# Masks read ahead of the stacks, staged writes from two engines, a normalisation moved to ScalarE, and transposing transfers in a last stage

## The edit

In the attention stage the mask rows of a pair are read before its stacks; of the three staged writes ScalarE issues one and SyncE two, two of the three as soon as the high part is there; the second normalisation runs on ScalarE, with a shift that GpSimd computes. In the last stage the rows are split into two bf16 parts before they are turned, written to memory and read back turned by the transfers, two groups ahead; ScalarE issues the output store. In the diff, words in angle brackets stand for unchanged or shortened code.

```diff
--- the attention stage, SyncE
+    SECOND, LOW = (1, 2), (2, 1)
+    def image(which, at, i):
+        return K.stacked[which, bass.ds(at.pair, 1), :, i * DH:(i + 1) * DH, :].rearrange(
+            "o t d (b x) -> (o d b) t x", x=2 * PT)
+    def staged(part):
+        return stg[:, part].rearrange("p m k -> p (m k)")
             def write_stage(s, which, at):
+                sp.wait_ge(sh, s + 5)
+                sp.dma_start(image(which, at, SECOND[which]), staged(0)).then_inc(wrote_second, 16)
                 sp.wait_ge(sl, s + 5)
-                for i, part in enumerate(((0, 0, 1), (0, 1, 0))[which]):
-                    to = K.stacked[which, bass.ds(at.pair, 1), :, i * DH:(i + 1) * DH, :]
-                    sp.dma_start(to.rearrange("o t d (b x) -> (o d b) t x", x=2 * PT),
-                                 stg[:, part].rearrange("p m k -> p (m k)")).then_inc(wrote, 16)
+                sp.dma_start(image(which, at, LOW[which]), staged(1)).then_inc(wrote_low, 16)
...
+            def read_masks(at):
+                if not first(at.pair, 2):
+                    sp.wait_ge(stmm, 4 * at.pair - 4)
+                sp.dma_start(kst[ROWS:ROWS + 65:64, at.buf, :, :], <mask_rows of the pair>).then_inc(stl[at.buf], 16)
+
             def read_stacks(s, at):
-                sp.wait_ge(wrote, 16 * WRITES * (s + 4))
-                if not first(at.pair, 2):
-                    sp.wait_ge(stmm, 4 * at.pair - 4)
+                sp.wait_ge(wrote_first, 16 * (s + 4))
+                sp.wait_ge(wrote_second, 16 * (s + 4))
+                sp.wait_ge(wrote_low, 16 * (s + 4))
                 for which, stack in enumerate((qst, kst)):
                     <two reads of 192 KB>
-                sp.dma_start(kst[ROWS:ROWS + 65:64, at.buf, :, :], <mask_rows of the pair>).then_inc(stl[at.buf], 16)
...
                 if r % 2 == 0 and inside(s + 2, n):
+                    read_masks(Batch(r, j, 2))
                     read_stacks(s, Batch(r, j, 2))
--- the attention stage, GpSimd, after(b): one more operation behind rs2
+                pool.tensor_scalar(sh2[:, :], mv2[:, 0:1], rs2[:, 0:1], -1.0, ALU.mult, ALU.mult).then_inc(sh2s, 1)
--- the attention stage, ScalarE
+            def normalise_out(b):            # in the slot: after inputs_high, before t_out
+                act.wait_ge(sh2s, b + 1)
+                if not first(b, 1):
+                    act.wait_ge(ttm, b)
+                act.activation(t[:, :], row(b), ACT.Identity, bias=sh2[:, 0:1], scale=rs2[:, 0:1]).then_inc(ts, 1)
+            def write_first(s, which, at):   # in the slot: after project_high, before normalise_in
+                act.wait_ge(sh, s + 5)
+                act.dma_start(image(which, at, 0), staged(0)).then_inc(wrote_first, 16)
             def project_high(s, which):
-                    act.wait_ge(wrote, 16 * WRITES * (s + 4))
+                    act.wait_ge(wrote_first, 16 * (s + 4))
+                    act.wait_ge(wrote_second, 16 * (s + 4))
--- the attention stage, VectorE
             def residual(b):
-                    dve.wait_ge(ts, b)
-            def normalise_out(b):
-                dve.wait_ge(rs2s, b + 1)
-                if not first(b, 1):
-                    dve.wait_ge(ttm, b)
-                dve.tensor_scalar(t[:, :], row(b), mv2[:, 0:1], rs2[:, 0:1], ALU.subtract, ALU.mult).then_inc(ts, 1)
             def project_low(s, which):
+                    dve.wait_ge(wrote_low, 16 * (s + 4))
--- the last stage, TensorE
-            def turn(q, c):
-                <waits>
-                for s in range(SC):
-                    mm = pe.transpose(tbank[:, s * P:(s + 1) * P], xh[:, s, c * P:(c + 1) * P], K.ident[:, :])
-                mm.then_inc(tmm, 1)
             def hidden(q, p, h, f):
                 if f == 0:
-                    pe.wait_ge(tl, DC * (q + 1))
+                    pe.wait_ge(turned[p], 64 * (h + 1))
...
-                    if f in (2, 4) and not last(q, nq, 1):
-                        turn(q + 1, (f - 2) // 2)
--- the last stage, ScalarE
-            def high(q, p, c):
-                act.activation(xT[:, p, 0, c, :], tbank[:, :], ACT.Copy).then_inc(th, 1)
+            def high(q):
+                act.wait_ge(xhs, q + 1)
+                if not first(q, 1):
+                    act.wait_ge(kept, 16 * q)
+                act.activation(xp[:, :, 0, :], xh[:, :, :], ACT.Copy).then_inc(th, 1)
+            def store(q):
+                act.wait_ge(o3, SC * q + SC)
+                act.dma_start(outv[bass.ds(q, 1)].rearrange("a p s d -> p (a s) d"), osb[:, :, :]).then_inc(stored, 16)
...
-                    if f in (3, 5) and not last(q, nq, 1):
-                        high(q + 1, 1 - p, (f - 3) // 2)
+                    if f == 4 and not last(q, nq, 2):
+                        high(q + 2)
+                    if f == 4 and not first(q, 2):
+                        store(q - 2)
                     chunk(q, f)
--- the last stage, GpSimd: deviation(q + 2) now ahead of deviation2(q - 1)
--- the last stage, SyncE
-            with sp.Fori(0, nq) as q:
-                sp.wait_ge(o3, SC * q + SC)
-                sp.dma_start(outv[bass.ds(q, 1)].rearrange("a p s d -> p (a s) d"), osb[:, :, :]).then_inc(stored, 16)
+            def keep(q):
+                sp.wait_ge(th, q + 1)
+                sp.wait_ge(tl, q + 1)
+                sp.dma_start(K.parts[bass.ds(q * G, G), :].rearrange("(s p) d -> p s d", p=P),
+                             xp[:, :, :, :].rearrange("p s a d -> p s (a d)")).then_inc(kept, 16)
+            def turn(q, p):
+                sp.wait_ge(kept, 16 * (q + 1))
+                if not first(q, 2):
+                    sp.wait_ge(hmm, (q - 1) * FC)
+                for part in range(2):
+                    for c in range(DC):
+                        at = part * D + c * P
+                        sp.dma_start(xT[:, p, part, c, :], K.parts[bass.ds(q * G, G), at:at + P], transpose=True
+                                     ).then_inc(turned[p], 16)
+            keep(0)
+            turn(0, 0)
+            keep(1)
+            for q, p, h in steps(sp, nq):
+                if not last(q, nq, 1):
+                    turn(q + 1, 1 - p)
+                if not last(q, nq, 2):
+                    keep(q + 2)
--- the last stage, VectorE
-            def low_part(q, p, c):
-                dve.tensor_tensor(xT[:, p, 1, c, :], tbank[:, :], xT[:, p, 0, c, :], ALU.subtract).then_inc(tl, 1)
+            def low_part(q):
+                dve.wait_ge(th, q + 1)
+                if not first(q, 1):
+                    dve.wait_ge(kept, 16 * q)
+                dve.tensor_tensor(xp[:, :, 1, :], xh[:, :, :], xp[:, :, 0, :], ALU.subtract).then_inc(tl, 1)
...
-                    if f == 0 and not last(q, nq, 1):
-                        normalise(q + 1)
-                    if f in (3, 5) and not last(q, nq, 1):
-                        low_part(q + 1, 1 - p, (f - 3) // 2)
-                    if f == 5 and not last(q, nq, 2):
-                        stats(q + 2)
+                    if f == 0 and not last(q, nq, 2):
+                        stats(q + 2)
+                    if f == 3 and not last(q, nq, 2):
+                        normalise(q + 2)
+                    if f == 5 and not last(q, nq, 2):
+                        low_part(q + 2)
```

More of the change, by code:

```diff
@@ L357, in cross_attention @@
     mv1, mv2, ve1, ve2 = sb("mv1", [P, 2]), sb("mv2", [P, 2]), sb("ve1", [P, 1]), sb("ve2", [P, 1])
-    rs1, sh1, rs2 = sb("rs1", [P, 1]), sb("sh1", [P, 1]), sb("rs2", [P, 1])
+    rs1, sh1, rs2, sh2 = sb("rs1", [P, 1]), sb("sh1", [P, 1]), sb("rs2", [P, 1]), sb("sh2", [P, 1])
     ld = [sem("ld0"), sem("ld1")]
@@ L362, in cross_attention @@
     negd = [sem("neg0"), sem("neg1")]
-    zeroed, wrote = sem("zeroed"), sem("stage_written")
+    zeroed = sem("zeroed")
+    wrote_first, wrote_second, wrote_low = sem("high_written"), sem("high_written_again"), sem("low_written")
     bn1, mv1s, ve1s, rs1s, sh1s, xhs = (sem(x) for x in ("bn1", "mv1", "ve1", "rs1", "shift1", "xhat"))
@@ L369, in cross_attention @@
     ymm, xress, bn2, mv2s, ve2s, rs2s, ln2s = (sem(x) for x in ("y_mm", "xres", "bn2", "mv2", "ve2", "rs2", "ln2"))
+    sh2s = sem("shift2")
     ts, ttm, tts, lgm, lgs = (sem(x) for x in ("t", "tT_mm", "tT", "logit_mm", "logit"))
-    WRITES, READS, NEGS = 3, 5, 3
+    READS, NEGS = 5, 3
     def row(b):
@@ L388, in write_stage, with read_stacks @@
             def write_stage(s, which, at):
+                sp.wait_ge(sh, s + 5)
+                sp.sem_inc(K.passed, 1)
+                sp.dma_start(image(which, at, SECOND[which]), staged(0)).then_inc(wrote_second, 16)
                 sp.wait_ge(sl, s + 5)
-                for i, part in enumerate(((0, 0, 1), (0, 1, 0))[which]):
-                    to = K.stacked[which, bass.ds(at.pair, 1), :, i * DH:(i + 1) * DH, :]
-                    sp.dma_start(to.rearrange("o t d (b x) -> (o d b) t x", x=2 * PT),
```

(129 more changed lines are left out.)

## What the kernel has to compute

```python
# x: (128, 128, 256); ctx: (128, 128, 256)
x = x + tanh(g_xattn[0]) * cross_attention(layernorm(x), ctx, ctx, mask, ...)   # 16 heads of 16, softmax
x = x + tanh(g_ffn[0])   * routed_ffn(layernorm(x), ...)                        # 8 experts, capacity 2560 rows
x = x + tanh(g_xattn[1]) * delayed_values(layernorm(x), ctx, ctx, ...)          # correlation, top 9 delays
x = x + tanh(g_ffn[1])   * ternary_ffn(layernorm(x), ...)

def cross_attention(Q, K, V, mask, ...):
    q, k, v = split_heads(Q @ Wq.T + bq), split_heads(K @ Wk.T + bk), split_heads(V @ Wv.T + bv)
    scores = einsum('bhqd,bhkd->bhqk', q, k) / sqrt(16)
    scores = where(mask == 0, -1e9, scores)
    return join_heads(einsum('bhqk,bhkd->bhqd', softmax(scores), v)) @ Wo.T + bo

def ternary_ffn(x, W_fc, ln_w, ln_b, W_proj):
    h = gelu(einsum('btd,hd->bth', x, absmean(W_fc)), approximate=False)      # 256 -> 1024
    return einsum('bth,dh->btd', layernorm(h, ln_w, ln_b), absmean(W_proj))   # 1024 -> 256
```

## Baseline

| what | value |
|---|---|
| median of the timed runs | 3646.55 us |
| profiled execution, its own time | 3666.31 us |
| its span in the profile | 3664.7 us |
| TensorE busy over the span | 3061.6 us (84%) |
| VectorE busy over the span | 2371.3 us (65%) |
| ScalarE busy over the span | 1676.5 us (46%) |
| mean granted TensorE clock | 0.931 |
| attention, stretch 85 to 1290 us: TensorE, VectorE, ScalarE busy | 1002.43, 983.65, 590.58 us |

### Profiler output for the unedited kernel

The page is one execution under the profiler, slowest core; times in us unless marked ns, Lnnn a source line. Parts: engine busy times, 40 slices in busy tenths (PEclk is TensorE's granted clock), DMA queues, the critical chain, the costliest instruction groups (busy, mean ns, idle before and its releaser), DMA issues. The chain is left out here.

```text
span 3664.7 us, 91872 instructions
## 1 busy us (share of the span) xinstructions
PE 3061.6 (84%) x29146; PEld 2171.3 (59%) x29326; DVE 2371.3 (65%) x5252; ACT 1676.5 (46%) x3317; POOL 1053.6 (29%) x1862
## 2 busy tenths in 40 slices
PE   3888888888888880159999999997998898999998
PEld 2666666666666660036666666664665795565565
DVE  3888888888888878722222222225776337999997
ACT  1444545444544433522222222223554237888886
POOL 2222222212222215731101111005775802333333
PEclk8999999999999985579999999998999999999999
DMA  3444444444444423232223222112332550000001
GB/s 95 115 130 117 125 122 122 124 115 125 121 125 114 128 60 106 98 97 70 59 61 79 70 70 59 47 41 83 107 108 84 131 150 13 29 29 29 23 29 35
DMA packets 342489, 315.15 MB, mean 86 GB/s; under 512 B 127315, under 2 KB 317782, under 8 KB 342358
## 3 DMA queue, kind: packets, MB, share of 16 engines
q1 hardware_dynamic: 305142, 244.18, 25.2%
q0 software_dynamic: 16096, 48.25, 4.2%
q10 hardware_dynamic: 21120, 20.97, 1.8%
HBM read 164.73 MB, written 125.99 MB: 79 GB/s over the span
## 5 line engine op out<-in xcount | busy, mean ns | idle before, releaser
L1215 PE MATMUL d_hb<-d_tT,d_w 128*128 128x512 bf16 x1820 | 454.8, 385 | 145.1 <-DMA d_tT<-parts 107.9
L1273 DVE SCALAR_TENSOR_TENSOR d_hT<-d_hb,d_hT 128x512 bf16<-128x512 f32 x320 | 221.2, 691 | 543.9 <-ACT d_hT L1253 543.9
L1227 PE MATMUL d_yb<-d_w,d_hT 128*128 128x256 bf16 x3840 | 458.4, 273 | 0.0
L1253 ACT ACTIVATE d_hT<-d_hb 128x512 bf16<-128x512 f32 x320 | 191.0, 597 | 550.2 <-PE d_hb L1215 532.7
L1227 PEld LDWEIGHTS d_yb<-d_w,d_hT 128*128 128x128 bf16 x3840 | 375.7, 98 | 94.7
L1215 PEld LDWEIGHTS d_hb<-d_tT,d_w 128*128 128x128 bf16 x1920 | 186.6, 99 | 333.0 <-issue 135.4
L647 ACT ACTIVATE a_pT<-a_st,a_maddT 128x1024 f32<-128x1024 f32 x256 | 285.1, 1114 | 173.4 <-PE a_st L505 173.4
L722 DVE TENSOR_REDUCE a_negm<-a_s 128x8 f32<-128x1024 f32 x256 | 311.7, 1218 | 37.1 <-PE a_s L491 36.7
L1855 PE MATMUL h_bank<-h_wp,h_hT 128*128 128x256 bf16 x2048 | 265.1, 273 | 0.7 <-DVE h_hT L2034 0.7
L1843 PE MATMUL h_bank<-h_xT,h_wf 128*128 128x512 bf16 x945 | 249.6, 381 | 8.2 <-issue 2.9
L1855 PEld LDWEIGHTS h_bank<-h_wp,h_hT 128*128 128x128 bf16 x2048 | 200.3, 98 | 78.1 <-DVE h_hT L2034 1.0
(11 more groups left out here) (292 smaller groups left out, 6625.9 us busy)
## 6 DMA issues: line engine op xcount, KB each, us to landing
stacked<-a_stg SPq DMA_DIRECT2D x384, 128.0 KB, 2.1
a_qst<-stacked SPq DMA_DIRECT2D x128, 192.0 KB
a_kst<-stacked SPq DMA_DIRECT2D x128, 192.0 KB
parts<-a_zeros SPq DMA_DIRECT2D x128, 160.0 KB, 2.5
eout<-d_ys ACTq DMA_DIRECT2D x40, 512.0 KB
xres<-x SPq DMA_DIRECT2D x128, 128.0 KB
a_cin<-ctx SPq DMA_DIRECT2D x128, 128.0 KB
e_cin<-ctx SPq DMA_DIRECT2D x128, 128.0 KB
```

The source lines that it names most:

```text
L1215: mm = pe.matmul(bank[:, 0:G], w1[:, ep, wp, c * FF + f * P:c * FF + (f + 1) * P], tT[:, p, tp, c, :], start=k == 0, stop=k == 5)
L1227: mm = pe.matmul(yb[s][:, 0:D], hT[:, f % RING, hp, s * P:(s + 1) * P], w2[:, ep, wp, f * D:(f + 1) * D], start=f == 0 and hp == 0 and wp ...
L1253: act.activation(hT[:, f % RING, 0, :], hb[f % 2][:, 0:G], ACT.Relu).then_inc(hh, 1)
L1273: dve.scalar_tensor_tensor(hT[:, f % RING, 1, :], hb[f % 2][:, 0:G], 0.0, hT[:, f % RING, 0, :], ALU.max, ALU.subtract).then_inc(hl, 1)
```

## Forecast, written ahead of the run

Attention was taken as bound by VectorE's floor and TensorE's waits hanging on SyncE's order, the last stage by VectorE once the transposes go. Sum: 3646.5 - 120 - 8, about 3518 us; range 3450 to 3590.

## On the chip

Run time went down by 0.58%.

The changed kernel takes 3633.09 us, the median of 13 runs (3622.83 to 3637.52), against 3651.93 us for the kernel before on the same chips (13 runs): a ratio of 0.9942, with a 95% interval of 0.9931 to 0.9954. It is faster by 0.6%, where 3.5% had been forecast, and lies 43 us above the top of the range.

The account below looks back on a forecast made before the run.

Parts of the forecast that it names:

- 120 us of it from attention: Attention term: a slot falls from a mean of 10.07 to 9.1 us, about 1.0 us x 124 slots = 120 us.
- 8 us from the last stage: Last-stage term: at most 25 us to be had, less a longer start and output-buffer waits; put at 8 us less.
- the stacks would leave about 1 us earlier: Attention, SyncE's order: two writes start before the low part, so stacks leave about 1 us earlier, without the mask row behind.
- VectorE's own floor: Attention's short slot, 8.99 us: VectorE busy nearly all of it; losing the 0.40 us normalisation lowers its floor to about 8.6.
- the wait for the row maxima: Attention, TensorE: 59.0 us in 48 waits; maxima were to leave about 1.5 us earlier, the wait not expected to vanish wholly.
- 1.0 us off each of 124 slots: Attention: every slot was to gain about 1.0 us, counted over 124 slots, giving 120 us.
- 9.1 was forecast: Attention: 9.1 us a slot against a mean of 10.07, because the stacks still need most of a slot to land.
- VectorE become the limit: Last stage: without the transposes VectorE limits, so at most about 4% of the stage's 600 us, 25 us, is available.
- The longer start: Last stage: split, write and turned read come ahead of the first product, a cost of about 8 us.
- The store that was to hold VectorE for its single buffer: Last-stage rival: late store holds VectorE 32 x 4 = 128 us, attention gains only 60; about 3715 us; slower overall 0.06.

## Review

### Why the prediction failed

The forecast was 3518 us, 128 us less than before, with 120 us of it from attention and 8 us from the last stage. The kernel gained 0.6% (a ratio of 0.9942). The attention part alone cost 0.3% by its ratio of 1.0034 (medians 3653.49 against 3645.85 us), and the last stage's part alone gained 0.9% (3615.16 against 3644.28 us).

**The main cause.** The mask row's read was put on SyncE's queue between the row maxima and the stack reads. In attention a pair of batches takes as long as one trip through a loop: scores, projection, split, staged write, issue, read of the stacks (the queries and keys that were written), scores. Handing one write to ScalarE and starting another earlier took 1.42 us off that loop; the stretch between the end of the maxima's issue and the first stack read put 1.09 us back, from 0.40 to 1.49 us. Of that, 0.78 us are the mask's issue and its wait (0.71 us are left with the mask read behind the stacks); the other 0.31 us are probably the three waits that the split writes need ahead of the reads instead of one, which was not tested. What was left of the gain, 0.28 us, went into the stretch from the scores to the projection, which grew from 5.60 to 5.91 us. With the mask read behind the stacks again and nothing else changed, the kernel took 3554.43 us instead of 3633.09; with the mask read issued by ScalarE, 3550.98 us. Against the kernel before that is 0.9760 and 0.9754 instead of 0.9942, so the mask's place cost 1.8%, which is three times the change's whole gain, and about half of what attention lacks to the forecast.

**The step that failed** is the sentence that the stacks would leave about 1 us earlier "without the mask row behind them", from which 120 us for attention were worked out. It counted the mask row as a cost where it stood, at the end of SyncE's issues, because TensorE's wait was put down to it. That name was only the last of five landings: the stacks need 6.17 us from the first issue to the scores with the mask last and 6.20 us with the mask first. And it counted nothing for the mask's issue at its new place. The stacks left only 0.28 us earlier, counted from the projection (8.39 to 8.11 us). With the mask out of the way they left 0.90 us earlier (7.49 us), so the rest of that step was of the right size.

**Floors.** The prediction took the short slot for VectorE's own floor and expected it to fall to 8.6 us when VectorE loses the 0.40 us normalisation. It did (9.25 to 8.64 us), and it was worth nothing, because the other slot became longer (10.86 to 11.55 us): where a loop sets the period of two slots, a shorter one only lengthens the wait. With the normalisation back on VectorE alone the kernel took 3633.55 us. The same holds for the wait for the row maxima, 59.0 us in 900 us of attention: it left the list of waits, further than forecast, with no gain to be seen. The forecast took 1.0 us off each of 124 slots, two for every pair; the earlier read of the stacks is worth its 0.90 us once a pair. The sum would have had to be made round the loop, not slot by slot.

**The size, even without the mask ahead.** With the mask read behind the stacks the two slots took 8.65 and 10.15 us, 9.40 on average, where 9.1 was forecast. That kernel's ratio of 0.976 and the 0.991 of the last stage's part leave 0.985 for attention, about 55 us instead of 120.

**The last stage.** The direction was right, and 8 us was too small. The forecast had VectorE become the limit, with at most 25 us to be had. The rows do not bear that out: between 3140 and 3600 us TensorE is busy for 457.29 of 460 us and waits 0.2 us in all, while VectorE is busy for 426.05 and waits 31.3 us for ScalarE. The bound took VectorE's work as given; it shrank by about 1 us a group, 0.81 of it in the normalisation (607 to 404 ns each). TensorE's transposes, which the transfers took over, had been 30.1 us in those 460. Which of the two losses set the new time of a group was not tested. A group fell by 1.03 us on average (18.82 to 17.79); from the first to the last output sum the stage took 551.4 instead of 583.3 us, 31.9 less, and its start became 5.3 us longer (43.7 to 49.0 us from the first statistics to the first output sum; TensorE waits 15.9 us there for the first turned rows). That is 27 us by the traces and 29 us by the runs. The longer start had been put at 8 us. The store that was to hold VectorE for its single buffer, which was also named as the strongest way to a slower kernel, landed 2.9 us after its issue, and no wait of VectorE for it appears among the waits.

**What stays open.** The attention part alone is slower by 7.6 us by the medians and by 12 us by the ratio (0.1% to 0.6%). Against the trace of the kernel before, the loop's sum explains 0.06 us a pair, or 4 us. That execution was a long one: the trace of the kernel with the last stage's part alone, whose attention is the same code, has a pair at 19.84 us instead of 20.11, and against it the changed attention, at 20.17 to 20.19, takes 0.33 to 0.35 us more, about 21 us over 64 pairs. So the traces show a loss too, and its size only as between 4 and 21 us. What holds the loop at 18.8 us once the mask is out of the way was not tested either.

### What to carry to other kernels

When the same wait returns every period, add up the loop that leads from it back to itself, and judge each move by what it does to that sum; the engine that is busiest and the transfer that the wait is named after may both be beside the point. On a queue that issues in order, a transfer put ahead of a critical one costs its issue and its waits, even if it moves few bytes (here 0.78 us for 8 KB): put it behind, or on an engine that is idle there. Moving work off an engine that does not set the period turned into a longer wait here.

### What the runs showed of the hardware that was not expected

The wait at the head of a pair can cost more than its own length: TensorE's granted clock is often lower behind it. Windows of the kernel after around the scores that began at 706.93 us after 1.78 us of idle time (stretch and its us; busy us of PE, PEld, DVE, ACT, POOL; granted clock; share of the DMA engines; GB/s):

```profile
702.00:706.90 4.90, 2.92 (x20) 2.11 (x18) 4.47 (x11) 2.84 (x6) 0.27 (x1) 1.00 1.00 236
706.90:708.10 1.20, 1.17 (x22) 1.01 (x23) 0.79 (x2) 0.38 (x1) 0.74 (x2) 1.00 1.01 349
708.10:711.50 3.40, 3.40 (x51) 2.92 (x52) 1.71 (x4) 2.09 (x4) 0.52 (x4) 0.50 0.29 79
711.50:717.00 5.50, 4.85 (x70) 3.69 (x64) 4.57 (x9) 2.75 (x5) 0.99 (x3) 1.00 0.12 42
```

The clock is 0.50, the lower of the two levels (1.2 GHz), for 3.40 us after TensorE had been idle for much of the 4.90 us before, and the same turn of the context inputs takes 0.63 us there and 0.38 us in the next slot:

```profile
708.64 0.63 PE L555 MATMUL a_f<-ident,a_cin 128*128 128x128 f32 x2
...
718.45 0.38 PE L555 MATMUL a_f<-ident,a_cin 128*128 128x128 f32 x2
```

This stretch lies inside the loop. That turn took over 0.5 us in 28 of 59 slots of the kernel after, in 20 of 60 before, and in 13 of 64 with the mask behind the stacks; the time from the scores to the projection was 5.91, 5.60 and 5.15 us on average. Pairs of one kernel differ in the same way: in the kernel after, the time was 6.03 us in the 28 pairs with the long turn and 4.46 us in 2 without, and with the mask behind the stacks 6.33 us in 13 and 4.50 us in 19. The number of such pairs therefore accounts for about the 0.76 us of this stretch, half of what the mask's move saved, and for about the 0.31 us that the change had added to it. That the shorter wait is what kept the clock up was not tested by itself. Between kernels the longer wait goes with more such pairs; within the kernel before the wait was hardly longer ahead of the 19 pairs with the long turn (1.44 us) than ahead of the 10 without (1.38 us).

The reads take about 6 us from issue to scores in each of the kernels. The first of the windows shows the sixteen DMA engines busy for a share of 1.00 while the stacks and the loads behind them land. That this is the reason was not tested: nothing was run that reads fewer bytes.
